# One set of 288-column products for the offset convolution, behind all transposes of a group

**Profile.** How to read it: one execution, slowest core, us unless ns; L and a number is a source line. 1 busy time by engine, 2 the same in 40 slices (tenths; PEclk the granted TensorE clock), 3 DMA queues, 4 the chain that set the end, 5 groups by cost and what they waited for, 6 DMA issues and landing times. The chain is left out here.

```text
span 580.9 us, 7805 instructions
## 1 busy us (share of the span) xinstructions
PE 466.6 (80%) x2631; PEld 349.3 (60%) x2631; DVE 310.5 (53%) x1190; ACT 223.7 (39%) x536; POOL 155.5 (27%) x161
## 2 busy tenths in 40 slices
PE   3887153397993698989988989989889795998997
PEld 2453032165682587646776777567767673776886
DVE  3063245615637697075468981645599813547322
ACT  0623254302252374072642760535427610353521
POOL 2111377300036563000336650002367500000000
PEclk9977675587897599999998999999999899799999
DMA  3768655349984352007845630068545300000000
GB/s 69 150 176 239 198 155 158 103 111 265 274 244 130 102 144 73 0 1 215 245 146 137 183 112 1 1 171 241 166 138 143 118 1 1 0 1 2 15 1 15
DMA packets 58328, 67.43 MB, mean 116 GB/s; under 512 B 8157, under 2 KB 50469, under 8 KB 58289
## 3 DMA queue, kind: packets, MB, share of 16 engines
q1 hardware_dynamic: 47826, 38.54, 24.5%
q0 software_dynamic: 9216, 28.32, 16.5%
q10 hardware_dynamic: 1247, 0.07, 0.1%
HBM read 38.57 MB, written 28.35 MB: 115 GB/s over the span
## 5 line engine op out<-in xcount | busy, mean ns | idle before, releaser
L399 POOL DMA_INDIRECT ring<-cells,cell x144 | 141.6, 984 | 269.1 <-DMA cells<-ring 216.3
L668 PE MATMUL bank<-xfT,w_up 96*128 96x288 f32 x288 | 81.4, 429 | 5.3 <-ACT hid L923 5.2
L679 PE MATMUL bank<-w_down,hid 128*108 128x192 f32 (+1 forms) x432 | 76.8, 332 | 5.5 <-ACT hid L923 5.5
L679 PEld LDWEIGHTS bank<-w_down,hid 128*108 128x108 f32 (+1 forms) x432 | 66.8, 165 | 11.8 <-ACT hid L923 8.8
L1061 DVE SCALAR_TENSOR_TENSOR bank<-ring,corner,bank 128x96 f32<-128x96 f32 x240 | 57.7, 316 | 20.9 <-ACT bank L813 20.7
L668 PEld LDWEIGHTS bank<-xfT,w_up 96*128 96x128 f32 x288 | 54.5, 199 | 20.0 <-ACT hid L923 7.2
L527 PE MATMUL bank<-shared,w_dcn 96*96 96x288 f32 x256 | 65.7, 418 | 0.6 <-issue 0.6
L527 PEld LDWEIGHTS bank<-shared,w_dcn 96*96 96x96 f32 x256 | 42.8, 168 | 21.7 <-issue 3.1
L438 PE MATMUL bank<-xt,w_stem 96*96 96x384 f32 x96 | 42.9, 585 | 14.5 <-ACT h L794 14.5
L923 ACT ACTIVATE hid<-bank,b_up 128x288 f32<-128x288 f32 x72 | 34.3, 494 | 43.5 <-PE bank L668 43.4
L504 PE MATMUL bank<-ident_sb,acc 128*96 128x128 f32 x144 | 28.2, 312 | 25.1 <-DVE acc L1061 21.3
(11 more groups left out here) (147 smaller groups left out, 634.6 us busy)
## 6 DMA issues: line engine op xcount, KB each, us to landing
cells<-ring SPq DMA_DIRECT2D x16, 1656.0 KB, 18.7
xs<-in_x_dram SPq DMA_DIRECT2D x32, 108.0 KB
ring<-cells,cell POOLq DMA_INDIRECT x144, 3.1
w_up<-in_L_ffn_W_dram SPq DMA_DIRECT2D x2, 864.0 KB
w_down<-in_L_ffn_W_dram SPq DMA_DIRECT2D x3, 576.0 KB
hid<-in_L_tok_dcn_w_dram SPq DMA_DIRECT2D x1, 1152.0 KB, 10.3
out_dram<-y SPq DMA_DIRECT2D x8, 81.0 KB
w_qk<-in_L_attn_W_qkv_dram SPq DMA_DIRECT2D x24, 24.0 KB
```

The source lines that it names most:

```text
L399: pool.indirect_dma_start(ring[:, k % SLOTS, j, :], None, table[0:HALF_CELLS, :] if k < EARLY else table, bass.IndirectOffsetOnAxis(ap=cel ...
L668: mm = pe.matmul(ps[5 + n % 2][:, 0:TOK], w_up[:, kt, e, 128 * f:128 * f + 128], xfT[:, kt, :], start=(kt == 0), stop=(kt == 1))
L679: mm = pe.matmul(down_out(e, t), hid[:, e % 2, f, t0:t0 + n], w_down[:, e, f, :], start=(f == 0), stop=(f == FCH - 1))
```

**Starting point.**

- median of 3 runs: 588.4 us (584.21 to 589.45)
- profiled execution, its own time: 582.68 us, span 580.9 us
- TensorE (PE) busy: 466.6 us, 80%
- VectorE (DVE) busy: 310.5 us, 53%
- ScalarE (ACT) busy: 223.7 us, 39%
- GpSimd (POOL) busy: 155.5 us, 27%
- granted TensorE clock, mean: 0.899 of full
- offset products, line 460: 256 instructions, median 432 ns each
- transposes into rows, line 453: 192 instructions, median 246 ns each

**Reference program.**

```python
h = conv2d(x, stem_w, stem_b, 4)                       # 32 x 96 x 24 x 24
h = leaky_relu(batchnorm(h, bn1_g, bn1_b, bn1_m, bn1_v))
offset = conv2d(h, off_w, off_b, 4)                    # 32 x 32 x 6 x 6: the offset convolution
h = deform_conv(h, offset, dcn_w, dcn_b)               # samples h bilinearly at 16 shifted taps
h = leaky_relu(batchnorm(h, bn2_g, bn2_b, bn2_m, bn2_v))
h = h.reshape(B, C, Ho * Wo).transpose(0, 2, 1)        # 32 x 36 x 192
h = h + attn(layernorm(h))                             # 12 heads, 64 exponential features
h = h + ffn(layernorm(h))                              # 3 experts of 768, the best one per image
```

**Change tried.** The loop over the 16 positions leaves the loop over the halves. Each product now takes the 144 columns of both halves as one operand of 288 columns, and all 16 stand behind the 12 sets of transposes. The semaphore that tells of the products counts one a group in place of two, and its two waiters follow it.

```diff
             def stem_rows(g):
                 for s in range(2):
                     for j in range(6):
                         ...
                         mm.then_inc(ht_mm, 1)
-                    for kw in range(STRIDE):
-                        for kh in range(STRIDE):
-                            rhs = bass.AP(h, s * GRID * ROWS + kw * ROWS + kh,
-                                          [[2 * GRID * ROWS, C1], [STRIDE, SUB * OUT_SIDE], [STRIDE * ROWS, OUT_SIDE]])
-                            mm = pe.matmul(ps[4][32 * kh:32 * kh + 32, SUBTOK * s:SUBTOK * (s + 1)],
-                                           w_off[:, STRIDE * kh + kw, :], rhs,
-                                           start=(kw == 0), stop=(kw == STRIDE - 1), skip_group_check=True)
-                    mm.then_inc(off_mm, 1)
+                for kw in range(STRIDE):
+                    for kh in range(STRIDE):
+                        rhs = bass.AP(h, kw * ROWS + kh, [[2 * GRID * ROWS, C1], [GRID * ROWS, 2],
+                                                          [STRIDE, SUB * OUT_SIDE], [STRIDE * ROWS, OUT_SIDE]])
+                        mm = pe.matmul(ps[4][32 * kh:32 * kh + 32, 0:TOK], w_off[:, STRIDE * kh + kw, :], rhs,
+                                       start=(kw == 0), stop=(kw == STRIDE - 1), skip_group_check=True)
+                mm.then_inc(off_mm, 1)
             ...
             def stem_bn(g, s):
                 if later(g):
-                    act.wait_ge(off_mm, 2 * (g - 1) + (s + 1))
+                    act.wait_ge(off_mm, g)
             ...
             def part_copy(g):
-                dve.wait_ge(off_mm, 2 * (g + 1))
+                dve.wait_ge(off_mm, g + 1)
```

**After the run.** New time over old: 1.015, so slower.

The changed kernel takes 596.05 us (median of 10, 589.97 to 602.19) against 587.41 us of the kernel before (10 runs). The ratio is 1.015, 95% interval 1.0095 to 1.0205: slower, above the range that was forecast. Ratios here leave out executions that took over 1.5% more than the fastest of their kernel, while medians hold all of them.

What follows compares the result with a forecast made beforehand. PE, with the copies emptying its two transpose banks, was taken to set the pace where the change acts. Group 1's loss and groups 2 and 3's gain or loss summed to 0.15 to 2.85 us slower: 589.5 us, range 584.5 to 593.

Steps and rivals of the forecast that it cites:

- The price of the set: Products of each group: joined set takes 3.6 to 4.5 us against 4.5 us for two sets, gaining 0 to 0.9 us.
- the other way that the prediction named: Products priced per instruction: joined set 2.25 us, groups 2 and 3 win 1.95 us each, 584.5 us; no separate chance given.
- Group 0: First group: the gather waits for the stored cells until 55.54, long after the products, so nothing shows.
- Group 1: Second half's transposes wait until 145.28 for VectorE's copy; all products now stand behind that wait, 1.35 to 2.25 us lost.
- Groups 2 and 3: Cheaper products against lost cover: net 0.6 us gained to 0.3 us lost in each of the two groups.
- lost cover: Groups 2 and 3: second half's first transposes no longer find both banks empty, about 0.3 us lost.
- the sum: All groups together: 0.15 us slower at one end, 2.85 us at the other, middle 1 to 2 us.

**Why the prediction was wrong.**

It forecast 589.5 us, 1 to 2 us slower; the kernel took 596.05, ratio 1.015 (1.0095 to 1.0205).

**The main cause is the place of the products, not their width.** With two sets of 144 columns put behind all transposes, the kernel took 594.44 us, ratio 1.0156, as slow as with one joined set. Three stretches, from a group's first transposes to those of the normed tokens, are 4.7 us longer in the profiled execution. The rest, about 4 us of 8.8, goes with a lower granted clock: 0.876 as the mean over an execution, for 0.893 and 0.894 of the kernel before in the two sessions of the other kernels.

**The price of the set: within the bounds, near the upper one.** The prediction put the joined set at 3.6 to 4.5 us, as against 4.5 us for two sets. From its start to the next work it takes 4.21 to 4.23 us, and the two sets took 4.37 us before (2.19 and 2.18), since the next work starts before the 2.25 us of a set's row are over. Two sets side by side took 4.22 us. So the columns set the price, 132 ns an instruction of 288 columns for 70 of 144; the other way that the prediction named, a price per instruction that would have made the kernel faster, is refuted.

**Group 0: right.** It said that nothing would show there, since the first gather waits for the stored cells. The joined set ended 3.2 us later (46.36 us, 43.20 before), and the gather started 0.44 us later (55.98 us, 55.54 before), no more than the group's first transposes did (31.28 us, 30.80 before). It still waits for the cells:

```profile
55.98 1.11 POOL L399 DMA_INDIRECT ring<-cells,cell  x1 [22.10 <-DMA cells<-ring]
```

**Group 1: right mechanism, a little over the upper end.** The forecast was that all products would stand behind the wait for VectorE's copy and cost 1.35 to 2.25 us. The stretch grew by 2.35 us: 2.01 us by the products behind the wait (4.22 us for 2.21), the rest by the transposes behind it, which took 2.37 us at a clock of 0.50 for 2.01 us at 0.81. With the joined set in group 1 alone the kernel took 1.0062 (1.0013 to 1.0112), 3.6 us.

**Groups 2 and 3: the step that failed.** The prediction put each of them at 0.6 us gained to 0.3 us lost, with "about 0.3 us" of lost cover. That counted only the time for which TensorE waits for a bank. With the joined set in these two groups alone the kernel took 7.6 us more (3.7 to 11.5). The wait is about that small where the clock stays up: the stretch then grew by 0.3 to 0.4 us. Where the clock fell to its lower level among the second half's transposes, they took 4.11 and 4.51 us for 3.28, and the stretches grew by 0.95 and 1.4 us. The larger part of the 7.6 us lies outside the stretches.

**What the sum did not hold at all: the clock.** In the traces of the eight kernels, the second half's transposes of groups 2 and 3 ran at 1.00 in all ten cases in which a set or a few added products stood among the transposes, and below it in three of the six in which nothing did (0.73, 0.55 and 0.56). With the joined set in groups 2 and 3 alone the kernel took 1.013, 7.6 us, for stretches only 1.7 us longer. With a few products put into the waits among the transposes of these two groups, and stretches as long, it took 1.0019, though the medians stand closer (5.5 and 3.1 us over before). With the first set computed at its old place as well, in all groups, it took 1.0108, close to its longer stretches (5.85 us of 6.4); the same in groups 2 and 3 alone took 1.0102, 6.0 us for 3.9, so 2.1 us are left there. The mean clock goes with it: 0.876 to 0.880 for the three kernels in which groups 2 and 3 have nothing in place of the set, 0.892 to 0.898 for the three in which TensorE has products there, 0.894 before. Most single pairs of these ratios have intervals that overlap, so the clock's part in the loss rests on the pattern over seven kernels and is not shown by one pair.

**What stays open.** It is open what exactly lets the clock fall among the transposes. The products added among the transposes also fill the waits, so no run tells the lack of products from the idle time. The idle time grew little: TensorE was idle for 1.7 us of the two halves' transposes with both sets of 144 columns behind them, and for 1.5 us before. Also open is why the mean clock is lower far from the place that was changed. In the changed kernel the last group's experts ran at 0.64 and 0.50 for 15 us, and the path from group 3's normed tokens to the end took 197.4 us for 191.9; with the joined set in groups 2 and 3 alone it took 197.6 us, with the same fall. These are the two traces in which the clock also fell in group 3's transposes; in the other six this path took 190.3 to 194.5 us. The two sets of 144 columns behind all transposes show neither fall, and were as slow. Long falls come in other places too: with the joined set in group 1 alone the clock was at its lower level for 13.65 us in a row long after that group, and with the few added products among the transposes for two such pieces.

```profile
319.23:332.88 13.65, 13.65 (x48) 10.62 (x46) 10.03 (x47) 4.71 (x14) 6.91 (x8) 0.50 0.53 137
```

So the loss falls in different places in different executions, and one trace of each kernel cannot say how often in which. In the kernel before, too, time and clock go together: its executions with a mean clock of 0.900 or more took 580.6 to 584.1 us, those with 0.884 or less 588.6 to 594.8. The Trainium skill, "TensorE: Matmul & The Clock Gate", "What's actually happening", says that the clock's watch on activity runs free of the kernel, so that one kernel shows different amounts of slow work from run to run. The executions here agree: the changed kernel's mean clock ran from 0.864 to 0.889 over those that its ratio uses.

**What to carry to other kernels.**

A set of products between two runs of transposes that wait for their banks to be emptied can do two things that a sum of work does not show. It fills waits: in group 1 its loss from there cost 2.0 us. And in groups 2 and 3 the clock stayed up in the transposes behind it (1.00 in every trace), while without it the clock fell in three cases of six. Before work is moved out of such a place, price the waits that it covered, and look at the granted clock of what is left, there and afterwards. And take one trace as one draw: here the execution profiled before was 4.7 us quicker than its kernel's median (582.68 and 587.41 us), so where the loss lies was asked of kernels that changed one place at a time, by the median and ratio of several executions.

**What the runs showed of the hardware that was not expected.**

The offset products took the same time at either level of the clock. Before, one set took 2.21 us at 0.50:

```profile
147.29:149.50 2.21, 2.21 (x33) 1.43 (x33) 0.55 (x1) 0.00 (x0) 0.00 (x0) 0.50 1.02 303
```

and 2.18 us at 1.00 in group 3:

```profile
386.85:389.03 2.18, 2.18 (x33) 1.25 (x32) 0.55 (x1) 0.12 (x1) 0.00 (x0) 1.00 1.00 284
```

The joined set took 4.21 us at 0.67 and 4.19 us at 1.00. It is 0.46 ns a column of an instruction (4.21 us over 32 x 288), and as much with two sets of half the width side by side (4.22 us over 64 x 144). What sets this pace no run tells; their operand steps through `h` with a stride, they have 32 weight columns, and no kernel here varied either. Other products paid for the clock in full: eight instructions of an expert's up-projection, 288 contiguous columns and 128 weight columns each, took 4.19 us at 0.50 in the changed kernel's last group and 2.19 us at 1.00 before.
